# Delta-rule scan: chunk decays in the key scales and the unit matrix, head mask on the steps, state transposed out of PSUM

**Profiler page.** One profiled execution on the slowest core, in us unless ns is written; L12 is line 12 of the kernel. 1 busy time (PEld: TensorE's weight loads), 2 busy tenths in 40 slices (PEclk: granted clock), 3 DMA queues, 4 the chain that ended last, 5 costly groups with the idle time before them and its releaser, 6 DMA issues. The chain is left out here.

```text
span 1246.1 us, 23945 instructions; the slowest of 8 cores (1231.2 to 1246.1 us)
## 1 busy us (share of the span) xinstructions
PE 916.3 (74%) x9788; PEld 426.1 (34%) x9788; DVE 684.8 (55%) x1369; ACT 529.6 (43%) x725; POOL 238.7 (19%) x218
## 2 busy tenths in 40 slices
PE   5679852231288989768567887999359999999456
PEld 2233321121167778633222233532013333333112
DVE  3543984142167474335545435869767777775142
ACT  3457782211212222144456533458315555556231
POOL 0000540220323233200010222737500000000011
PEclk9799985555555555559788998999679999999777
DMA  5014003553413212201010001000144434330210
GB/s 142 1 37 153 16 0 67 95 100 70 87 41 49 49 34 35 79 10 68 1 41 1 1 1 65 0 1 1 33 101 106 99 97 107 99 97 17 95 42 17
DMA packets 123589, 67.12 MB, mean 54 GB/s; under 512 B 94496, under 2 KB 108336, under 8 KB 122800
## 3 DMA queue, kind: packets, MB, share of 16 engines
q1 hardware_dynamic: 122960, 65.47, 21.6%
q0 software_dynamic: 512, 0.02, 0.0%
HBM read 29.89 MB, written 15.87 MB: 37 GB/s over the span
## 5 line engine op out<-in xcount | busy, mean ns | idle before, releaser
L1363 DVE TENSOR_REDUCE att_heads_maxima<-att_heads_peek 128x1 f32<-128x512 f32 x238 | 157.3, 689 | 67.8 <-PE att_heads_peek L1274 67.8
L1350 ACT ACTIVATE att_heads_probs<-att_heads_scores 128x1024 f32<-128x1024 f32 x128 | 130.5, 1024 | 133.4 <-PE att_heads_scores L1294 133.4
L1294 PE MATMUL att_heads_scores<-att_heads_q,att_heads_k 128*128 128x512 f16 (+1 forms) x512 | 152.0, 385 | 3.0 <-DVE att_heads_maxima L1363 2.9
L2033 PE MATMUL delta_scan_banks<-delta_scan_movers,delta_scan_uw 32*32 32x128 f32 x2048 | 120.2, 416 | 7.9 <-issue 7.7
L1274 PE MATMUL att_heads_peek<-att_heads_k,att_heads_q 112*128 112x512 f16 x238 | 91.4, 388 | 25.4 <-DMA att_heads_k<-att_dot_k 25.0
L1980 PE MATMUL delta_scan_banks<-delta_scan_moving,delta_scan_k_write 32*32 32x128 f32 x1024 | 24.4, 415 | 106.8 <-ACT delta_scan_moving L2084 106.8
L2049 PE MATMUL delta_scan_banks<-elta_scan_steps_of_state,delta_scan_state 32*32 32x64 f32 x2048 | 87.2, 308 | 17.3 <-DVE delta_scan_state L2251 13.6
L2006 PE MATMUL delta_scan_banks<-delta_kept_qkv,main_x 32*32 32x32 f32 x2048 | 94.9, 241 | 4.8 <-issue 2.3
L2112 ACT ACTIVATE delta_scan_halves<-delta_scan_banks,delta_scan_parity 128x64 f32<-128x64 f32 x128 | 33.3, 311 | 151.1 <-DVE delta_scan_scaled_state L2248 124.2
L2006 PEld LDWEIGHTS delta_scan_banks<-delta_kept_qkv,main_x 32*32 32x32 f32 x2048 | 83.4, 151 | 9.7 <-issue 3.5
L1294 PEld LDWEIGHTS att_heads_scores<-att_heads_q,att_heads_k 128*128 128x128 f16 (+1 forms) x512 | 45.1, 98 | 98.6 <-ACT att_heads_probs L1350 52.9
(11 more groups left out here) (278 smaller groups left out, 1697.3 us busy)
## 6 DMA issues: line engine op xcount, KB each, us to landing
att_heads_k<-att_hel_k SPq DMA_DIRECT2D x96, 128.0 KB, 2.3
delta_scan_tables<-delta_tables SPq DMA_DIRECT2D x48, 128.0 KB
ffn_experts<-in_expert SPq DMA_DIRECT2D x2, 2056.0 KB
delta_gram<-delta_scan_gram_rows SPq DMA_DIRECT2D x16, 256.0 KB, 4.3
att_o<-att_heads_out_copy SPq DMA_DIRECT2D x16, 256.0 KB, 2.4
att_heads_q<-att_hel_q SPq DMA_DIRECT2D x96, 32.0 KB, 1.9
att_heads_k<-att_dot_k SPq DMA_DIRECT2D x48, 64.0 KB, 2.2
main_x<-in_x SPq DMA_DIRECT2D x4, 512.0 KB, 11.4
```

The lines of the kernel that those rows point to most:

```text
L1294: mm = nc.tensor.matmul(scores[:, t % 2, j], k[0:rows, slot, number, tile * P:(tile + 1) * P], q[0:rows, slot, number], start=number == 1, ...
L1350: nc.scalar.activation(probs[:, t % PROBS], scores[:, t % 2], ACT.Exp, scale=LOGIT_SCALE).then_inc(probs_ready, 1)
L1363: nc.vector.tensor_reduce(maxima[:, tile, part:part + 1], peek_place(g), AX.X, ALU.max).then_inc(peek_read, 1)
L2033: mm = nc.tensor.matmul(banks[to, work(2 * j + place), at:at + P], uw[rows_of, i % UW_RING, w, tile * P + W * r:tile * P + W * r + W], mov ...
```

**Timings so far.**

| | before |
|---|---|
| time, median of 3 | 1248.96 us |
| profiled execution: its own time, its span | 1247.83 us, 1246.1 us |
| spans of the 8 cores | 1231.2 to 1246.1 us |
| mean granted TensorE clock of the 8 cores | 0.784 to 0.792 |
| busy: PE, PEld, DVE, ACT, POOL | 916.3, 426.1, 684.8, 529.6, 238.7 us |
| first and last `advance` (L2049) | 355.1 and 542.2 us |
| granted TensorE clock from 200 to 543 us | 0.50 |

**Reference program.**

```python
def _l2n(t):
    return t / jnp.maximum(jnp.linalg.norm(t, axis=-1, keepdims=True), 1e-06)
...
q = _causal_dwconv(x @ Wq, qcw, qcb)
k = _causal_dwconv(x @ Wk, kcw, kcb)
v = _causal_dwconv(x @ Wv, vcw, vcb)
...
Q = _l2n(heads(q, DK))
Kh = _l2n(heads(k, DK))
V = heads(v, DV)
alpha = jnp.clip(jax.nn.sigmoid(x @ Wa + ba), ALPHA_MIN, 1.0)
beta = jnp.minimum(jax.nn.sigmoid(x @ Wb + bb), BETA_MAX)
...
def step(S, inp):
    qt, kt, vt, at, bt = inp
    v_hat = jnp.einsum('bij,bi->bj', S, kt)
    err = vt - v_hat
    S = at[:, None, None] * S + bt[:, None, None] * (kt[:, :, None] * err[:, None, :])
    o = jnp.einsum('bij,bi->bj', S, qt)
    return (S, o)
S0 = jnp.zeros((BH, DK, DV), x.dtype)
_, O = lax.scan(step, S0, (Q.swapaxes(0, 1), Kh.swapaxes(0, 1), V.swapaxes(0, 1), alpha.T, beta.T))
...
x = x + 0.5 * _L0_ffn_ref(_layernorm(x, axis=-1), ...)     # gated experts
x = x + _L0_attn_ref(_layernorm(x, axis=-1), ...)          # the scan above
x = x + 0.5 * _L0_ffn_ref(_layernorm(x, axis=-1), ...)
x = x + 0.5 * _L1_ffn_ref(_layernorm(x, axis=-1), ...)     # mixture of prototypes
x = x + _L1_attn_ref(_layernorm(x, axis=-1), ...)          # softmax attention
x = x + 0.5 * _L1_ffn_ref(_layernorm(x, axis=-1), ...)
```

**Change tried.** The decay at a chunk's end is no longer multiplied into the state. It goes into the scales of the write keys (`ratio`) and into the unit matrix of the addend, so that the product in PSUM has it already. The mask that keeps the two heads of a quadrant apart is put on the step matrices: `finish_steps` becomes two `scalar_tensor_tensor` operations, one for each head, which multiply by a column of `parity` and add an addend that GpSimd has masked with it. `next_state` is then the transpose alone, from PSUM into `state`. GpSimd's two copies and one decay product per block become six products with broadcast operands, and the tile layout of `addend` changes.

```diff
--- before.py
+++ after.py
@@ -1773,6 +1773,9 @@
                     nc.vector.reciprocal(ratio[:], tables[:, K_READ]).then_inc(tables_step, 1)
                     dve.wait_ge(tables_step, 6)
                     nc.vector.tensor_tensor(ratio[:], ratio[:], tables[:, K_WRITE], ALU.mult).then_inc(tables_step, 1)
+                    dve.wait_ge(tables_step, 7)
+                    of_chunks = ratio[:].rearrange("p (m t) -> p m t", t=CHUNK)
+                    nc.vector.tensor_tensor(of_chunks, of_chunks, ends[:].unsqueeze(2).broadcast_to(of_chunks.shape), ALU.mult).then_inc(tables_step, 1)
 
                 decays()
 
@@ -1842,11 +1845,9 @@
         gram_rows = s.sb("gram_rows", [P, 2, QUADS, 2, 2 * W])
         lanes = s.sb("lanes", [P, 2, STEPS_OF_UNIT, C, C])
         movers = s.sb("movers", [P, BLOCKS, 2, 2, CT, QUADS, W])
-        addend = s.sb("addend", [P, 2, CT, GROUPS_OF_BLOCK * 2, 2, W])
-        decays = s.sb("decays", [P, 2, CHUNKS_OF_BLOCK, CT, W])
+        addend = s.sb("addend", [P, 2, GROUPS_OF_BLOCK, CT, 2, 2, W])
         uw = s.sb("uw", [P, UW_RING, 2, D])
         steps_of_state = s.sb("steps_of_state", [P, STEP_RING, CT, 2, 2 * W])
-        scaled_state = s.sb("scaled_state", [P, 2, CT, W])
         state = s.sb("state", [P, 2, CT, W])
         halves = s.sb("halves", [P, 2, 2, CT, P])
         terms = c["own"][:].rearrange("p t n -> p (t n)")
@@ -1864,8 +1865,8 @@
         solve_step, solve_stored = s.sem("solve_step"), s.sem("solve_stored")
         solved_loaded = [s.sem(f"solved_loaded{slot}") for slot in range(SPREAD_RING)]
         applied, uw_ready, group_ready = s.sem("applied"), s.sem("uw_ready"), s.sem("group_ready")
-        k_rows_ready, addend_set, addend_ready, decays_ready = s.sem("k_rows_ready"), s.sem("addend_set"), s.sem("addend_ready"), s.sem("decays_ready")
-        step_ready, sums_ready, sums_scaled, state_ready = s.sem("step_ready"), s.sem("sums_ready"), s.sem("sums_scaled"), s.sem("state_ready")
+        k_rows_ready, addend_ready = s.sem("k_rows_ready"), s.sem("addend_ready")
+        step_ready, sums_ready, state_ready = s.sem("step_ready"), s.sem("sums_ready"), s.sem("state_ready")
         halves_ready, o_ready = s.sem("halves_ready"), s.sem("o_ready")
 
         def scaled_at(step):
@@ -2041,7 +2042,7 @@
                     group, half = divmod(chunk, 2)
                     pe.wait_ge(state_ready, chunk + 1)
                     if half == 0:
-                        pe.wait_ge(step_ready, group + 1)
+                        pe.wait_ge(step_ready, 2 * group + 2)
                     for tile in range(CT):
                         at = (CT + tile) * P + half * 2 * W
                         for r in range(QUADS):
@@ -2104,7 +2105,7 @@
                     i, g = divmod(group, GROUPS_OF_BLOCK)
                     act.wait_ge(sums_ready, 2 * group + 2)
                     if group + 1 < DELTA_GROUPS:
-                        act.wait_ge(sums_scaled, 2 * group + 2)
+                        act.wait_ge(state_ready, 2 * group + 3)
                     if g == 0 and i >= 2:
                         act.wait_ge(o_ready, i - 1)
                     of_heads = banks[:, work(group), CT * P:].rearrange("p (c a x h t) -> p x h c a t", c=CT, a=2, x=2, h=2)[:, 1]
@@ -2153,18 +2154,16 @@
                 def fill_addend(i):
 
                     if i >= 2:
-                        pool.wait_ge(step_ready, GROUPS_OF_BLOCK * (i - 1))
-                    for h in range(2):
-                        nc.gpsimd.tensor_copy(addend[:, i % 2, :, :, 1, h * C:(h + 1) * C],
-                                              q[:, :, tokens(i, P)].rearrange("p c (g t) -> p c g t", t=C)).then_inc(addend_ready, 1)
-
-                def fill_decays(i):
-
-                    if i >= 2:
-                        pool.wait_ge(sums_scaled, CHUNKS_OF_BLOCK * (i - 1))
-                    nc.gpsimd.tensor_tensor(decays[:, i % 2].rearrange("p j c e -> p c j e"),
-                                            decay[:, :, tokens(i, CHUNKS_OF_BLOCK)].unsqueeze(3).broadcast_to([P, CT, CHUNKS_OF_BLOCK, W]),
-                                            mask[:].unsqueeze(1).unsqueeze(1).broadcast_to([P, CT, CHUNKS_OF_BLOCK, W]), ALU.mult).then_inc(decays_ready, 1)
+                        pool.wait_ge(step_ready, 2 * GROUPS_OF_BLOCK * (i - 1))
+                    for tile in range(CT):
+                        steps = addend[:, i % 2, :, tile]
+                        of_chunks = [P, GROUPS_OF_BLOCK, 2, W]
+                        nc.gpsimd.tensor_tensor(steps[:, :, :, 0], decay[:, tile, tokens(i, CHUNKS_OF_BLOCK)].rearrange("p (g a) -> p g a", a=2).unsqueeze(3).broadcast_to(of_chunks),
+                                                eye[:].unsqueeze(1).unsqueeze(1).broadcast_to(of_chunks), ALU.mult).then_inc(addend_ready, 1)
+                        for h in range(2):
+                            nc.gpsimd.tensor_tensor(steps[:, :, :, 1, h * C:(h + 1) * C], q[:, tile, tokens(i, P)].rearrange("p (g a t) -> p g a t", a=2, t=C),
+                                                    parity[:, h:h + 1].unsqueeze(2).unsqueeze(3).broadcast_to([P, GROUPS_OF_BLOCK, 2, C]), ALU.mult
+                                                    ).then_inc(addend_ready, 1)
 
                 def add_halves(i):
 
@@ -2175,19 +2174,14 @@
                     write_keys(step)
                     if step >= FIRST_DVE_STEPS:
                         scale_step(pool, nc.gpsimd, step)
-                    if step == FIRST_DVE_STEPS:
-                        pool.wait_ge(prepared, 4)
-                        nc.gpsimd.tensor_copy(addend[:].rearrange("p s c g x t -> p (s c g) x t")[:, :, 0],
-                                              eye[:].unsqueeze(1).broadcast_to([P, 2 * CT * GROUPS_OF_BLOCK * 2, W])).then_inc(addend_set, 1)
+                pool.wait_ge(prepared, 4)
                 pool.wait_ge(decay_loaded, CT * 16)
                 pool.wait_ge(ratio_ready, 2)
                 scale_k_rows(0)
                 fill_addend(0)
-                fill_decays(0)
                 for i in range(BLOCKS):
                     if i + 1 < BLOCKS:
                         scale_k_rows(i + 1)
-                        fill_decays(i + 1)
                         fill_addend(i + 1)
                     if i >= 1:
                         add_halves(i - 1)
@@ -2233,22 +2227,19 @@
 
                     i, g = divmod(group, GROUPS_OF_BLOCK)
                     if g == 0:
-                        dve.wait_ge(addend_ready, 2 * (i + 1))
+                        dve.wait_ge(addend_ready, 3 * CT * (i + 1))
                     dve.wait_ge(group_ready, group // 2 + 1)
-                    nc.vector.tensor_tensor(steps_of_state[:, group % STEP_RING].rearrange("p c a x -> p c (a x)"),
-                                            banks[:, work(group), 0:CT * P].rearrange("p (c x) -> p c x", c=CT),
-                                            addend[:, i % 2, :, 2 * g:2 * g + 2].rearrange("p c a x t -> p c (a x t)"), ALU.add).then_inc(step_ready, 1)
+                    for h in range(2):
+                        steps = steps_of_state[:, group % STEP_RING].rearrange("p c a (x h t) -> p h (c a x) t", h=2, t=C)[:, h]
+                        products = banks[:, work(group), 0:CT * P].rearrange("p (y h t) -> p h y t", h=2, t=C)[:, h]
+                        added = addend[:, i % 2, g].rearrange("p c a x (h t) -> p h (c a x) t", t=C)[:, h]
+                        nc.vector.scalar_tensor_tensor(steps, products, parity[:, h:h + 1], added, ALU.mult, ALU.add).then_inc(step_ready, 1)
 
                 def next_state(chunk):
                     group, half = divmod(chunk, 2)
-                    if chunk % CHUNKS_OF_BLOCK == 0:
-                        dve.wait_ge(decays_ready, chunk // CHUNKS_OF_BLOCK + 1)
                     dve.wait_ge(sums_ready, chunk + 1)
                     source = banks[:, work(group), CT * P:].rearrange("p (c a x) -> p c a x", c=CT, a=2)[:, :, half, 0:W]
-                    nc.vector.tensor_tensor(scaled_state[:, chunk % 2], source, decays[:, chunk // CHUNKS_OF_BLOCK % 2, chunk % CHUNKS_OF_BLOCK], ALU.mult
-                                            ).then_inc(sums_scaled, 1)
-                    dve.wait_ge(sums_scaled, chunk + 1)
-                    nc.vector.transpose(state[:, (chunk + 1) % 2], scaled_state[:, chunk % 2]).then_inc(state_ready, 1)
+                    nc.vector.transpose(state[:, (chunk + 1) % 2], source).then_inc(state_ready, 1)
 
                 for h in range(2):
                     nc.vector.tensor_reduce(parity[:, h:h + 1], c["head_sum"][:, h * HD:P:W], AX.X, ALU.add).then_inc(prepared, 1)
@@ -2280,7 +2271,6 @@
                             solve(0, op)
                 for op in range(EARLY_SOLVE):
                     solve(1, op)
-                dve.wait_ge(addend_set, 1)
                 for group in range(2):
                     finish_steps(group)
                 for chunk in range(CHUNKS):
```

**Predicted.** Chain latency was taken to bound the scan, 0.25 us a link, at most 32 us, capped by TensorE and VectorE. Terms of 8, 4, 4 and 2 us less 0.3 gave 17 to 18, put at 16: 1233 us, range 1222 to 1243.

**Effect.** Change in run time: -0.4%.

The changed kernel takes 1245.37 us (median of 8 runs) and the kernel before, timed beside it, 1248.12 us (8 runs). The ratio is 0.996, with a 95% interval of 0.9941 to 0.998: about 5 us or 0.4% faster (2.5 to 7.4 us by the interval), where 16 us were forecast. The measured time lies above the stated range. The spans of the eight cores go from a mean of 1240.2 to 1233.8 us.

What follows compares the result with a forecast made beforehand.

Steps and rivals of the forecast that it cites:

- the chain is 1.28 us a link and latency-bound: Scan: product, scaling, transpose, next product run serially at about 1.28 us a chunk; dropping the scaling saves 0.25 us each.
- TensorE's floor is 1.17 us a chunk: Scan chunks with apply: advance, prepare and apply need about 1.17 us of TensorE, so only 0.11 of 0.25 us shows.
- the 8 us that the 74 apply chunks should give: Scan chunks with apply work and no solve: 0.11 us saved in each, 8 us together.
- the 2 us that a lower floor might add: Scan: TensorE's share after a wait may be somewhat overstated, which adds some 2 us of gain.
- the last 16 chunks keep the whole 0.25 us, 4 us: End of the scan, without apply work: each chunk keeps the full 0.25 us saving, 4 us.
- loads that come late: Some of the 17 to 18 us gain may go to late loads at the shorter pace, hence 16 us.
- the 38 solve chunks give 4 us, with VectorE as the limit: Solve chunks: VectorE's queue limits; finish costs 0.14 us more per chunk in the mean, leaving 0.11 of 0.25, 4 us.
- the small terms: One more VectorE product before the convolutions costs 0.3 us; GpSimd's dearer addends lie a block ahead.
- The counter-case: Strided finish and PSUM transpose take 0.3 us more per chunk, lengthening the chain: about 1256 us; chance of slower 0.07.

**Why the prediction was wrong: TensorE's instruction supply, not the chain, sets the pace of the scan.**

**The main cause.** In the scan's chunks with apply work TensorE cannot start a chunk more often than every 1.40 us, because its instructions arrive in transfers of 16 KB, 256 instructions or 2.67 chunks, and one such transfer followed the last after 3.76 us before the change and 3.74 us after it. The change shortened the common link of the chain (one chunk's transpose on VectorE, TensorE's product, the next transpose) from 1.28 to 1.07 us there, and the stops of TensorE behind the transfers took it back: they came at 68 of 99 transfers and lasted 0.60 us before, and came at all 95 and lasted 0.91 us after. Two experiments on the changed kernel isolate it. With three quarters of the columns taken from half of the prepare matmuls, and as many instructions, the ratio to the kernel before stayed at 0.9969 (0.996 with them). With 16 instructions more a chunk (matmuls of two columns and their weight loads) the kernel became 32 us slower. And with the apply matmuls left out of both kernels, 64 instructions a chunk, the change shortened the scan by 17.6 us, against 5.2 us with them. TensorE's clock did not differ: the granted clock was 0.50 to 0.53 over chunks 69 to 111 in all these kernels.

The Trainium skill, in Runtime: NRT & Kernel Launch, section Instruction fetch mechanics, says that instructions are refilled in 16 KiB blocks of 256, fetched while the current block runs. The trace agrees on the block: TensorE's instruction queue moved 82 packets of 16,384 bytes on each core, and TensorE stood after every 256 of its records. The same section says that the cost of crossing a block is mostly hidden. In this scan the measurement differs and decides: in the changed kernel TensorE stood for 0.91 us at each block in the mean.

**Step: the chain is 1.28 us a link and latency-bound.** Right for a single link and wrong for the mean. The forecast took one link with a wait of 0.77 us, in the middle and at the end of the scan, and read the pace from it. But in the kernel before 73 links with apply and without VectorE's solve operations took 103.9 us, 1.42 us each, and between the links of 1.28 stood some of 1.8 us. The difference of 0.14 us a chunk, 10 us in all, was already in that trace. It was the supply of instructions: with apply left out of the kernel before, the same links took 1.30 us each.

**Step: TensorE's floor is 1.17 us a chunk.** This is the step that failed: the floor is 1.40 us a chunk. The 1.17 was taken as the interval of 1.69 us between two products (440.12 and 441.81 us) less a wait of 0.52 us for the state. That measures TensorE between two of its stops: the transfers around this interval ended at 437.95 and 441.57 us on that core, and TensorE goes on some 1.4 us after such an end. It is also an interval in which VectorE was busy with solve operations. With its instructions there TensorE can do better than 1.17: in the changed kernel two products were issued 1.06 us apart (487.60 and 488.66 us) with prepare and apply between them. Over a whole block of 256 instructions it did not do better than 1.40 in the mean, as the stops come in; the forecast put nothing for them. So of the 8 us that the 74 apply chunks should give, and the 2 us that a lower floor might add, 0.8 us came (103.9 to 103.1 us). With apply left out of both kernels the same links gave 12.6 us (95.2 to 82.6 us).

**Step: the last 16 chunks keep the whole 0.25 us, 4 us.** The common link is indeed 1.02 us there in place of 1.28. But of the stretch of 15 links only 2.0 us were gained (22.9 to 20.9 us): what it takes beyond 15 common links grew from 3.8 to 5.6 us. Most of that is one long link, 2.6 to 6.2 us on the eight cores before and 2.9 to 7.8 us after. On one core TensorE's weight loads stand from 520.56 to 524.94 us in the changed kernel, while 512 KB loads of x fill the DMA engines, and go on 1.3 us after the next 16 KB have come. That the loads delay that transfer is the likely reading; no run took them away. The forecast had set 1 to 2 us aside for loads that come late.

**Step: the 38 solve chunks give 4 us, with VectorE as the limit.** They gave 2.5 us (58.7 to 56.2 us). The price of the two finish operations was right, 335 ns each against an estimate of 0.33 us (at 405 ns for the one operation before, 0.13 us more a chunk in the mean, where the forecast wrote 0.14), and with finish as one operation the kernel was no faster (0.9965 of the kernel before, against 0.996). With apply left out of both kernels these links gave 4.9 us (57.5 to 52.6 us), so that the rest of this term came too, once TensorE had fewer instructions and less work.

**Steps on the small terms.** The transpose from PSUM costs 247 ns against 245 ns from SBUF. GpSimd's dearer addends (the unit matrix and queries that VectorE adds) held VectorE up for 0.4 us in all on the profiled core. The counter-case, in which strided finish operations and the PSUM transpose cost 0.3 us a chunk more than the rows say, did not occur.

**The sum.** Forecast 16 us, measured 5: 0.8 from the apply chunks, 2.5 from the solve chunks, 2.0 from the end. Every operation cost what it was said to cost; the supply of instructions, which no term held, took the rest.

**What to carry to other kernels.**

Before a shorter chain is priced, divide the whole stretch by its number of links: where the mean (here 1.42 us) is above the common link (1.28), look for something periodic that already sets the pace, since it can take the gain, as it did here. Where many small matmuls are issued, count instructions as well as columns: here 256 TensorE instructions took 3.74 to 3.88 us in the mean, a single wait of the kind "issue" every 2.67 chunks was their mark, and the number of 16 KB packets on TensorE's instruction queue over the stretch, times 3.7 us, gave the floor. In this stretch the gain lay in fewer TensorE instructions (32 fewer a chunk, with their work, took 24.5 us off the changed scan); an operation taken from VectorE gave 0.8 us over 73 chunks.

**What the runs showed of the hardware that was not expected.**

- Transfers of TensorE's instructions followed each other every 3.74 to 3.88 us in the mean (single ones 3.3 to 6.0 us) where TensorE stood at each of them: the transfer itself takes 1.07 us, TensorE goes on 1.39 us after its end (standard deviation 0.09 over 95 transfers), and the next one starts 1.3 to 1.5 us later in the mean. At 256 instructions, 3.74 us is 14.6 ns an instruction.
- The interval hardly depended on the matmuls' length: 3.74 us in the changed kernel and 3.81 us with three quarters of the columns taken from half of the prepare matmuls.
- With 64 TensorE instructions a chunk a transfer lasts for four chunks, and its cost is mostly but not wholly hidden: chunks 69 to 111 took 1.14 us each where the common link was 1.02, and 1.30 us where it was 1.28.
